# A decoder layer with a quantised feed-forward part: three stages in one block, with parts of the work put in other places

**Profile.** One profiled execution on the slowest core, in us unless ns is written; L12 is line 12 of the kernel. 1 busy time (PEld: TensorE's weight loads), 2 busy tenths in 40 slices (PEclk: granted clock), 3 DMA queues, 4 the chain that ended last, 5 costly groups with the idle time before them and its releaser, 6 DMA issues. The chain is left out here.

```text
span 1333.4 us, 27769 instructions
## 1 busy us (share of the span) xinstructions
PE 1201.2 (90%) x8850; PEld 901.2 (68%) x8850; DVE 1110.1 (83%) x2358; ACT 872.4 (65%) x2290; POOL 344.9 (26%) x431
## 2 busy tenths in 40 slices
PE   1689999999999999999999999999867868859598
PEld 1467766777776777766777766776536757659598
DVE  6269999999999999999999999999863448958698
ACT  1466766766767766766766767666423459959695
POOL 0223343233343233343233342322300000000043
PEclk9999999999999999999999999999968979979799
DMA  5100000100000000000000000000000000000033
GB/s 162 34 27 17 20 20 27 31 19 18 18 18 24 31 18 18 18 18 25 30 18 18 18 18 27 29 20 5 5 8 4 0 0 1 0 0 0 18 104 100
DMA packets 35042, 33.07 MB, mean 25 GB/s; under 512 B 4148, under 2 KB 34604, under 8 KB 34988
## 3 DMA queue, kind: packets, MB, share of 16 engines
q1 hardware_dynamic: 32704, 31.50, 7.8%
q10 hardware_dynamic: 2284, 0.89, 0.3%
HBM read 25.04 MB, written 7.34 MB: 24 GB/s over the span
## 5 line engine op out<-in xcount | busy, mean ns | idle before, releaser
L564 ACT ACTIVATE Px<-score 125x896 f32<-125x896 f32 x192 | 176.4, 919 | 186.8 <-PE score L1081 116.0
L732 DVE TENSOR_REDUCE Zc<-Px 125x8 f32<-125x896 f32 x192 | 207.2, 1079 | 32.6 <-ACT Px L564 32.6
L750 DVE TENSOR_REDUCE nmax_c<-score 125x8 f32<-125x896 f32 x192 | 206.1, 1073 | 2.1 <-PE score L1003 1.8
L557 ACT ACTIVATE Ps<-score,nmax_s 112x112 f32<-112x112 f32 x512 | 173.6, 381 | 5.7 <-DVE nmax_s L757 5.7
L1081 PE MATMUL score<-sel,nmaxT 128*125 128x448 f32 x384 | 126.4, 410 | 1.9 <-ACT nmaxT L570 1.9
L486 POOL TENSOR_TENSOR Kbd_hi<-Ks_hi,mask 128x448 fp32r<-128x448 f32 x64 | 63.9, 999 | 229.5 <-DVE Ks_lo L766 229.5
L507 POOL TENSOR_TENSOR rstd<-vare,half 112x1 f32<-112x1 f32 x64 | 35.0, 546 | 332.5 <-DVE vare L842 332.5
L557 ACT ACTIVATION_READ_ACCUMULATOR Ps<-score,nmax_s 112x1 f32 x512 | 120.2, 235 | 0.0
L1092 PE MATMUL outX<-Px,Vn 125*32 125x224 f32 x1536 | 106.4, 365 | 2.3 <-DVE Vn L743 2.2
L1003 PE MATMUL score<-Qbd_hi,KxT_hi 64*125 64x448 f32 x384 | 90.9, 470 | 3.6 <-ACT Px L564 2.8
L570 ACT ACTIVATE nmaxT<-maxT 128x125 fp32r<-128x125 f32 x192 | 53.5, 279 | 51.9 <-PE maxT L1075 51.7
(11 more groups left out here) (245 smaller groups left out, 3541.2 us busy)
## 6 DMA issues: line engine op xcount, KB each, us to landing
ctx_in<-in_ctx SPq DMA_DIRECT2D x32, 375.0 KB
x_in<-in_x SPq DMA_DIRECT2D x32, 112.0 KB, 2.1
x_scratch<-x SPq DMA_DIRECT2D x32, 112.0 KB, 1.9
x2T_all<-x_scratch SPq DMA_DIRECT2D x32, 112.0 KB, 2.1
out<-x2T_all SPq DMA_DIRECT2D x32, 112.0 KB, 1.9
raw_w_up<-in_w_up SPq DMA_DIRECT2D x1, 768.0 KB, 5.5
raw_w_down<-in_w_down SPq DMA_DIRECT2D x1, 768.0 KB, 7.4
raw_w_gate<-in_w_gate SPq DMA_DIRECT2D x1, 768.0 KB, 9.5
```

The costliest lines, as they stand in the source:

```text
L557: ins = act.activation(Ps[:, g, :], score[slot][0:L, h // QUAD, (h % QUAD) * L:(h % QUAD + 1) * L], ACT.Exp, bias=nmax_s[:, g:g + 1], accu ...
L564: act.activation(Px[u % 2][:].rearrange("s (q h) l -> s q (h l)", q=2), score[SLOT_OF[f"C{u}"]][0:C, :, 0:QW], ACT.Exp).then_inc(exp_c, 1)
L732: dve.tensor_reduce(Zc[p][:], Px[p][:], AX.X, ALU.add).then_inc(z_c, 1)
L750: dve.tensor_reduce(nmax_c[u % 2][:, 0:OCT].rearrange("s (q h) -> s q h", q=2), score[SLOT_OF[f"C{u}"]][0:C, :, 0:QW].rearrange("s q (h l) ...
```

**Starting point.**

| | us |
|---|---|
| median of 3 runs (lowest, highest) | 1333.27 (1332.06, 1335.41) |
| profiled execution: its own time, its span | 1335.2, 1333.4 |
| last attention work, first feed-forward work in the trace | 1000.8, 1002.3 |
| gate stage, first and last matmul start | 1007.84, 1078.10 |
| up stage, first and last matmul start | 1091.75, 1166.40 |
| hidden stage, first and last matmul start | 1181.70, 1242.91 |
| busy over the span | PE 1201.2, DVE 1110.1, ACT 872.4, POOL 344.9 |

**Computes.**

```python
def act_qdq(x):
    qmax = 2.0 ** (ACT_BITS - 1) - 1.0          # 16 bits
    scale = jnp.maximum(jnp.max(jnp.abs(x)) / qmax, 1e-12)
    return jnp.clip(jnp.round(x / scale), -qmax - 1.0, qmax) * scale
...
x = act_qdq(x)                                  # (32, 112, 256)
up = act_qdq(x @ lpbq_dequant(w_up).T)          # (32, 112, 768)
gate = act_qdq(x @ lpbq_dequant(w_gate).T)
sig = fixed_qdq_u16(jax.nn.sigmoid(gate))
gate = act_qdq(gate * sig)
o = act_qdq(gate * up)
return o @ lpbq_dequant(w_down).T
```

**Modification.** The three blocks become one, `gate_and_up`, with one count of finished half products running through all stages (`GATE`, `UP`, `HIDDEN`).

- Gate stage: ACT stores half 0, converts the next group's x, stores half 1; DVE finds maxima by halves, the second half's in the next step, ahead of the next quantising.
- Before the up stage: PE does two of four transposes of w_down and the first half product of the up stage, then the gate maximum's product with ones; the other two transposes come inside the first up group. ACT runs a one-column sigmoid earlier. Conversions of x for the first up group are made in the last gate step.
- Up stage: the conversions of x for groups 1 to 7 are done by POOL.
- Up to hidden: the up maximum is spread, gathered and made into a scale before the last half of glu; PE makes both half products of the first hidden group before the glu maximum's product with ones; ACT converts x for the first hidden group between the last two sigmoids, and rounds both up halves before it waits for the glu scale. In the hidden steps ACT's order is: up integers, glu integers, x parts, up integers, glu integers.

```diff
-            gate_product(nc, x2T_all, xmax_all, wT["w_gate"], ident, ones, U, xh, tiny)
-            gated(nc, x2T_all, wT["w_up"], w_down, wd, ident, ones, U, up_q, xh, tiny)
-            hidden_values(nc, x2T_all, wT["w_up"], w_down, ident, ones, U, up_q, xh, tiny)
+            gate_and_up(nc, x2T_all, xmax_all, wT["w_gate"], wT["w_up"], w_down, wd, ident, ones, U, up_q, xh, tiny)
...
         @block.gpsimd
...
+            def up_parts(g, p):
+
+                pool.wait_ge(product, g * 2 + (NH - 2))
+                pool.tensor_copy(xh[p][0][:], xpart(x2T_all, g, 0))
+                pool.tensor_copy(xh[p][1][:], xpart(x2T_all, g, 1)).then_inc(up_parts_done, 1)
...
         @block.scalar
...
+            def gate_step(g, p, last):
+                store_gate(g, 0)
+                if last:
+                    parts(UP, 0, 0)
+                else:
+                    act.wait_ge(xpart_done, g + 2)
+                    parts(GATE, g + 1, 1 - p)
+                store_gate(g, 1)
...
+            def up_step(g, p, last):
+                sigmoid(g, 0)
+                if isinstance(g, int) and g == 0:
+                    down_high(2)
+                    down_high(3)
+                if last:
+                    parts(HIDDEN, 0, 0)
+                sigmoid(g, 1)
...
+            def hidden_step(g, p, last):
+                first = isinstance(g, int) and g == 0
+                up_integers(g, 0)
+                if first:
+                    up_integers(g, 1)
+                    act.wait_ge(scales_ready, 1)
+                glu_integers(g, 0)
                 if not last:
-                    parts(g + 1, 1 - p)
...
+                    parts(HIDDEN, g + 1, 1 - p)
+                if not first:
+                    up_integers(g, 1)
+                glu_integers(g, 1)
+
+            act.wait_ge(xpart_done, 1)
+            parts(GATE, 0, 0)
+            over_groups(act, gate_step)
+            down_high(0)
+            down_high(1)
+            act.activation(warm[:], ident[:, 0:1], ACT.Sigmoid)
+            act.wait_ge(gate_ready, 1)
+            over_groups(act, up_step)
+            act.wait_ge(up_ready, 1)
+            over_groups(act, hidden_step)
...
         @block.vector
...
+            def gate_step(g, p, last):
+                if not isinstance(g, int) or g > 0:
+                    largest_gate(g - 1, 1)
                 if not last:
                     quantise_x(g + 1)
-                dve.wait_ge(stored, g * 2 + 2)
-                dve.tensor_reduce(maxima[:, bass.ds(g, 1)], U[:, bass.ds(g, 1)], AX.XYZ, ALU.max,
-                                  apply_absolute_value=True).then_inc(maxed, 1)
...
+                largest_gate(g, 0)
...
+            def up_step(g, p, last):
+                largest_up(g, 0)
+                glu(g, 0)
+                if isinstance(g, int) and g == 0:
+                    down_low(2)
+                    down_low(3)
+                else:
+                    largest_glu(g - 1, 1)
+                largest_up(g, 1)
+                if last:
+                    dve.wait_ge(up_maxed, NH)
+                    top["up"].spread_out(dve, maxima["up"][:])
+                    largest_glu(g, 0)
+                    top["up"].gather(dve)
+                    small.quantiser(top["up"].top, tiny["x_scale"], tiny["up_scale"], tiny["up_inv"])
+                    dve.tensor_copy(tiny["up_unit"][:], tiny["up_scale"][:]).then_inc(up_ready, 1)
+                    glu(g, 1)
+                else:
+                    glu(g, 1)
+                    largest_glu(g, 0)
...
+            over_groups(dve, gate_step)
+            largest_gate(NG - 1, 1)
+            dve.wait_ge(gate_maxed, NH)
+            top["gate"].spread_out(dve, maxima["gate"][:])
+            down_low(0)
+            down_low(1)
+            top["gate"].gather(dve)
...
         @block.tensor
...
+            def up_step(g, p, last):
+                products(UP, w_up, g, p, 0, up_maxed, gate_stored)
+                if isinstance(g, int) and g == 0:
+                    pe.wait_ge(lo_done, 2)
+                    top["gate"].tensor(pe)
+                    turn_down(2)
+                    pe.wait_ge(top["gate"].top_done, 1)
+                    turn_down(3)
+                products(UP, w_up, g, p, 1, up_maxed, gate_stored)
+
+            def hidden_step(g, p, last):
+                products(HIDDEN, w_up, g, p, 0, up_q_done, up_maxed)
+                if isinstance(g, int) and g == 0:
+                    top["up"].tensor(pe)
+                products(HIDDEN, w_up, g, p, 1, up_q_done, up_maxed)
+                if isinstance(g, int) and g == 0:
+                    top["glu"].tensor(pe)
+
+            pe.wait_ge(ones_done, 1)
+            top["x"].tensor(pe)
+            over_groups(pe, gate_step)
+            turn_down(0)
+            turn_down(1)
+            over_groups(pe, up_step)
+            over_groups(pe, hidden_step)
+            top["h"].tensor(pe)
```

More of the change, by code:

```diff
@@ L1310, in over_groups @@
         step(g, g % 2, g == NG - 1)
[L1313 to L1333, removed]
 class Steps:
@@ L1353, in quantiser, with gate_and_up, sb @@
         self.done(self.dve.tensor_scalar(inv[:], inv[:], unit[:, 0:1], None, ALU.mult))
-def gate_product(nc, x2T_all, xmax_all, w_gate, ident, ones, U, xh, tiny):
+def gate_and_up(nc, x2T_all, xmax_all, w_gate, w_up, w_down, wd, ident, ones, U, up_q, xh, tiny):
+    GATE, UP, HIDDEN = 0, 1, 2
+    N = HG * GT
+    N_FILLS = 2 * KT
     with ExitStack() as ctx:
+        def sb(name, shape, dt=F32):
+            return ctx.enter_context(nc.sbuf_tensor(name, shape, dt))
         def sem(name):
             return ctx.enter_context(nc.semaphore(name))
-        xq = ctx.enter_context(nc.sbuf_tensor("xq", [P, KT, GT], I16))
-        maxima = ctx.enter_context(nc.sbuf_tensor("gate_maxima", [P, NG], F32))
+        xq = sb("xq", [P, KT, GT], I16)
+        warm = sb("g_warm", [P, 1])
+        maxima = {n: sb(f"{n}_maxima", [P, NH]) for n in ("gate", "up", "glu", "h")}
+        room = up_q[:].rearrange("p g m t -> p (g m t)")
+        sig = [room[:, 2 * k * N:2 * (k + 1) * N].bitcast(F32).rearrange("p (m t) -> p m t", m=HG) for k in range(2)]
+        gate_q = [room[:, (4 + k) * N:(5 + k) * N].rearrange("p (m t) -> p m t", m=HG) for k in range(2)]
+        sig_q = [room[:, (6 + k) * N:(7 + k) * N].bitcast(U16).rearrange("p (m t) -> p m t", m=HG) for k in range(2)]
+        ints = w_down[:].rearrange("p k n -> p (k n)").bitcast(I16)
+        glu_q = [ints[:, h * N:(h + 1) * N].rearrange("p (m t) -> p m t", m=HG) for h in range(2)]
@@ L1364, in gate_product @@
         bank = [ctx.enter_context(nc.psum_tensor(f"gbank{h}", [P, HG, BANK], F32)) for h in range(2)]
-        spread = [ctx.enter_context(nc.psum_tensor(f"gspread{p}", [P, BANK], F32)) for p in range(2)]
+        spare = [ctx.enter_context(nc.psum_tensor(f"gspare{p}", [P, BANK], F32)) for p in range(2)]
         ones_done, steps, xq_done, xpart_done = (sem(f"g{n}") for n in ("ones_done", "steps", "xq_done", "xpart_done"))
-        x_parts, product, stored, maxed = (sem(f"g{n}") for n in ("x_parts", "product", "stored", "maxed"))
@@ L1368, in gate_product @@
-        top = [GlobalMax(ctx, nc, n, ones, ident, spread[k][:, 0:P]) for k, n in enumerate(("x_top", "gate_top"))]
+        x_parts, up_parts_done, product = sem("x_parts"), sem("up_parts_done"), sem("product")
+        gate_stored, gate_maxed, gate_ready = sem("gate_stored"), sem("gate_maxed"), sem("gate_ready")
+        turned, hi_done, lo_done = sem("d_turned"), sem("d_hi_done"), sem("d_lo_done")
+        up_maxed, up_ready, scales_ready = sem("up_maxed"), sem("up_ready"), sem("scales_ready")
@@ new lines, in gate_and_up @@
+        gate_q_done, sig_done, sig_q_done = sem("gate_q_done"), sem("sig_done"), sem("sig_q_done")
+        glu_done, glu_maxed = sem("glu_done"), sem("glu_maxed")
+        glu_q_done, up_q_done, h_done, h_maxed = sem("glu_q_done"), sem("up_q_done"), sem("h_done"), sem("h_maxed")
+        TURN = HG * P
+        places = {"x": spare[1][:, TURN:TURN + P], "gate": spare[1][:, TURN:TURN + P], "up": spare[1][:, TURN:TURN + P],
+                  "glu": spare[0][:, TURN:TURN + P], "h": spare[1][:, TURN:TURN + P]}
@@ L1369, in gate_product, with down_part, turned_rows @@
+        top = {n: GlobalMax(ctx, nc, f"{n}_top", ones, ident, place) for n, place in places.items()}
         block = ctx.enter_context(nc.Block())
+        def down_part(half, f):
+            return wd[half][:, (f % 2) * HG:(f % 2 + 1) * HG, (f // 2) * P:(f // 2 + 1) * P]
+        def turned_rows(f):
+            return spare[f % 2][:, 0:TURN].rearrange("p (m n) -> p m n", m=HG)
         @block.gpsimd
@@ L1373, in _ @@
             pool.memset(ones[:], 1.0).then_inc(ones_done, 1)
+            def up_parts(g, p):
[3 more added lines that the diff above has]
+            def up_step(g, p, last):
+                if not last:
+                    up_parts(g + 1, 1 - p)
+            over_groups(pool, up_step)
```

(130 more changed lines are left out.)

71 lines of the change are left out of this document (8 added, 63 removed).

**Forecast.** No single engine was taken as full: rings of waits set each stage's pace, chains of short steps end it. Gains 9 + 8.5 + 6 + 7.5 = 31, 2 kept back: 1304 us, 8 times in 10 between 1296 and 1314.

**Outcome.** The kernel now needs 1.6% less time.

The kernel with the change takes 1311.8 us (median of 4 runs, 1310.24 to 1315.76), the one before 1333.95 in the same series; the ratio is 0.9839, 95% interval 0.9811 to 0.9867, so 22 us are gone. The profiled execution took 1310.24 us, its span is 1308.4.

What follows compares the result with a forecast made beforehand.

Steps and rivals of the forecast that it cites:

- Gate stage, forecast 9: First to last gate matmul: with maxima per half and conversion between stores, PE's 7.35 us per group sets the pace; gain 9.
- Passage from the last gate matmul to the first glu product, forecast 8.5: Gate to up: half the maximum, 4 transposes, x conversions and table load leave the chain; 20.7 us to 12.
- First glu to first hidden product, forecast 15 in two terms: Up stage at DVE's 8.8 us per group, gain 6; passage from last glu to first hidden product, gain 9.
- 2 kept back for POOL and DVE disturbing each other: Allowance of 2 us taken off the summed gain of 31 for POOL and DVE disturbing each other.
- The hidden stage stays at PE's pace: Hidden stage: PE was to keep setting the pace; no gain or loss entered in the sum.
- The restart of PE at half clock after standing idle: Up to hidden: PE, idle some microseconds, may drop to half clock again, taking 2.5 us off that gain of 9.
- The strongest way to end slower: POOL over 12 us per group or slowing DVE by a third, gate ring not shortened: 1336 us; slower 0.03.
- products made ahead and the scale done ahead: Up to hidden: PE's first two halves, their integers and the up scale done ahead leave about 7.5 of 18.3 us.

**Why the prediction was right, and which of its steps were not.**

The forecast was 1304 us, between 1296 and 1314, and 1311.8 was measured: in the range, but at its slow end. 29 us of gain were forecast, 22 came. That is 1.6%; if "same" means within 2% of the time before, the result is "same", to which I gave a chance of 0.02 against 0.95 for "faster". The sum hides errors on both sides, so that the total landed in the range partly by luck.

The main cause of the gain is that waits in rings and in the standing stretches between the stages are no longer there (a ring is a circle of steps on several engines, each waiting for the one before), not that less work is done: in the same 50 us of the gate stage PE was busy for 44.8 us before and for 50.0 after. Three terms of nearly the same size make it in the traces. The gate stage, from its first to its last matmul, went from 70.3 to 59.5 us. Its order alone (maxima by halves, the conversion between ACT's two stores), put into the kernel before, brought 9.8 of the 22 us (1324.5 against 1334.3). The passage to the first glu product went from 20.7 to 11.0 us, and the stretch from there to the first hidden product from 90.9 to 79.5. Against them stands a loss of 9.7 us in the hidden stage, 6.6 of it from the new order of ACT's work there.

- Gate stage, forecast 9: right in its mechanism, and 1.8 below the trace's 10.8. A maximum over the whole group, the quantising, the conversions and the stores ran in a ring of 8.92 us. With maxima by halves and the conversion between the stores PE is busy without a gap, 7.1 to 7.3 us a group. The working had a slip: seven groups at 1.57 us less each make 11, not the "about 10" that I wrote, and I took another one off because the conversion seemed to have only 0.4 us to spare, of which nothing was lost: ACT waits 0.62 us for PE behind it. With the order alone the stage gained 9.3 us.
- Passage from the last gate matmul to the first glu product, forecast 8.5, in the trace 9.7: right. Of its pieces two were seen by themselves. With only the gate stage's order changed the passage took 19.16 us instead of 20.70, so half a maximum is worth 1.5. With one group's conversions of x put ahead of the first sigmoid it took 12.7 instead of 11.0, so such a pair costs 1.7. The others (4.7 us of transposes, a second pair of conversions, a table load of 1.28) are read from the trace before, not shown one by one.
- First glu to first hidden product, forecast 15 in two terms (6 in the up stage, 9 behind it), less 2 kept back for POOL and DVE disturbing each other: 11.5. The mechanism was right: DVE, not ACT, sets the group's pace, and the passage from the last glu product to the first hidden one shrank from 18.3 to 7.15 us. That passage holds nearly all of the 11.5; from the first to the last glu product it is 72.3 us against 72.7, as what POOL gave there was spent on the up scale's chain (3.4 us), on transposes moved in, and on collisions. What was mis-sized is the collision of POOL and DVE, for which I had kept back the 2 us. It is not a general slowing. In five of the eight groups a glu product waited for a conversion's end, 2.06 to 2.21 us from its start to the next instruction's where 1.46 to 1.48 is usual, 3.3 us in all; such a group takes 9.45 us, one without a collision 8.8. With POOL's conversions held back until they fall beside the maxima every product took 1.55 us, which shows the cause; but then PE waited for x, and the kernel took 1315.0 us, not clearly apart from 1311.8. With the conversions on ACT it took 1320.5. So POOL's share is real, some 6 us by the marks of the traces, even with the collision. The Trainium skill, "SBUF — State Buffer", section "Who interferes with whom", has the rule that a two-input DVE instruction on SBUF and a GpSimd instruction reading SBUF exclude each other. By that rule, these runs agree.
- "The hidden stage stays at PE's pace": this step failed, and it is the largest error. I took it that the conversion of x would stay ahead of PE in the new order of ACT, as in the gate stage, and didn't lay the two chains beside each other. In the gate stage ACT stores and converts behind the first half in 3.0 us, against 3.6 us of matmuls for the second half: it fits. In the hidden stage it rounds up, rounds glu and converts, 4.4 us against 3.6: it doesn't, and the excess, with the latencies at both ends, comes back in every group, 8.45 us instead of 7.25. With the conversion moved back to the head of ACT's step (but in the first) and nothing else changed, the group fell to 7.2 us, the stretch from the first to the last hidden product from 64.8 to 58.2, and the kernel to 1306.1 us. That kernel is about 2 us from the 1304 forecast: the forecast described a kernel without this ring, though with terms that were off on both sides.
- The restart of PE at half clock after standing idle, for which I had named up to 2.5 us and taken 1.5 off the sum, ahead of the first hidden product: it came, but behind that product. Between its early products and the second hidden group PE did only the glu maximum's small product; behind that it stood for 4.64 us, and then ran at half clock; the second group came 9.6 us after the first, 7.9 before the change, so the restart and the wait for x cost 1.7 us here.
- The strongest way to end slower (POOL too slow, or slowing DVE by a third) didn't occur: a conversion takes POOL 0.94 us when undisturbed, as long as ACT's. Its own sum was off as well: 25 us and the 9 of the gate stage on top of 1304 are 1338, not 1336.
- The up scale's chain (spreading and gathering the up maximum and making the scale), moved ahead of the last half of glu, is a small part: with it put back the stretch from the first glu product to the first hidden one grew by 1.8 us, and the kernel took 1314.0 us, not told apart from 1311.8. What I named in one breath, products made ahead and the scale done ahead, are not equal: the 11.5 us hold about 4.4 for the conversions on POOL, 1.8 for the chain, and the rest, some 5, for what the joint block allows. This last is what remains after subtraction, and no run showed it alone.

**What to carry to other kernels.**

When a step is moved behind another one on an engine, write down the whole chain from the event that starts it to the one it releases, and compare it with what the released engine still has to do: 3.0 us against 3.6 fitted in one stage of this kernel, 4.4 against 3.6 cost 6.6 us in the other, from what looks like the same order. Work given to POOL should be laid beside DVE instructions with one input in SBUF, and then still early enough for its reader; measure both sides, as here the collision went and a wait came in its place. And set marks at the same work in both traces before believing a sum: here a loss of 9.7 us stood hidden between gains of 32.

**What the runs showed that I had not expected.**

- How long PE stays at half clock after the same pause differs from one execution to another. In the kernel after and in the one with the hidden stage's conversion back at the head of ACT's step, PE did the same work before the pause, the pause was 4.64 us both times, and the matmuls stood 0.37 us apart for the first 2.8 us in the one (granted clock 1.2 GHz of 2.4), for 4.7 us in the other. PE's timeline of the kernel after, where the spacing falls to 0.20:

```profile
1158.77 0.74 PE L1608 MATMUL gbank<-xq_hi,w_upT_hi 128*128 128x448 f32 x1 [4.64 <-ACT xq_lo L1401]
...
1161.17 0.56 PE L1608 MATMUL gbank<-xq_hi,w_upT_hi 128*128 128x448 f32 x1
1161.54 0.40 PE L1609 MATMUL gbank<-xq_lo,w_upT_hi 128*128 128x448 f32 x1
1161.78 0.36 PE L1610 MATMUL gbank<-xq_hi,w_upT_lo 128*128 128x448 f32 x1
```

- Which of POOL and DVE has to wait, and how often they meet, isn't fixed. In the kernel with the hidden stage's conversion moved back, whose up stage is the same as in the kernel after, only three glu products were held up, not five, and twice it was only the conversion that waited, for a product that kept its 1.54 us. From the first to the last glu product it took 70.9 us instead of 72.3; two hold-ups fewer, at 0.65 us each, make 1.3 of that. The trace of that kernel:

```profile
1107.28 2.38 POOL L1386 CAST xq_hi<-x2T_all 128x896 fp32r x1 [6.40 <-PE gbank L1612]
1107.32 1.54 DVE L1515 TENSOR_TENSOR U<-up_q 128x1344 int16 x1
```

- POOL converts 128x896 from int16 to f32r in 0.94 us, the same as ACT, though in the attention part the same POOL needs 0.93 to 1.00 us for a two-input product of 128x448, half the elements.
- With no wait of PE in either, a gate group took 7.20 us in the kernel after and 7.35 in the kernel with only the gate order changed (ACT's stores of the first half, over two groups at full clock). The matmuls stood 0.200 us apart in the one and 0.204 in the other. I have no cause for this.
